# Row statistics by squares on ScalarE, centred output weights, and a flat order of all engines

## The edit

Mean and variance are no longer made with `bn_stats` in the third phase. The rows of the output weights are centred once on the chip, so that y has mean zero. ScalarE takes the sums of squares with an activation and its accumulator (y, x1, f2), one of its copies the mean of the rows of x, and VectorE's product in `ffn_out` gives the sum of f2. Epsilon goes in as a bias. The residual is one fused operation, and `t1` is gone. Mean squares over a head lose their scaling operation. The loops that ordered each engine's list (`lead_step`, `chunk_step`, `tail_step`, `end_step`) are replaced by one flat list of calls for each engine; this changes the order in all phases, that of the loads too.

```diff
+            def y_squares(n):
+                act.wait_ge(s["ymm"], n + 1)
+                act.wait_ge(s["r1"], n)
+                for j in range(2):
+                    last = act.activation(squares[:, j, :], y_bank(n)[:, D * j:D * j + D], ACT.Square, bias=eps_root[:, :], scale=1.0 / ROOT,
+                                          accum_out=sums[:, 0, j:j + 1])
+                last.then_inc(s["y_sums"], 1)
+
+            def x_means(n):
+                act.wait_ge(s["x_in"], 32 * n + 32)
+                act.wait_ge(s["xT"], n)
+                for j in range(2):
+                    last = act.activation(xn2[:, j, :], x_in[:, j, :], ACT.Copy, scale=-1.0 / D, accum_out=shift[:, 0, j:j + 1])
+                last.then_inc(s["x_mean"], 1)
+                act.wait_ge(s["x_mean"], 2 * n + 1)
+                act.activation(shift[:, 1, :], shift[:, 0, :], ACT.Identity, bias=eps_root[:, :], scale=1.0 / ROOT).then_inc(s["x_mean"], 1)
+
+            def x_squares(n):
...
+                for j in range(2):
+                    last = act.activation(xn2[:, j, :], x1[:, n % 2, j, :], ACT.Square, bias=shift[:, 1, j:j + 1], scale=1.0 / ROOT,
+                                          accum_out=sums[:, 1, j:j + 1])
+                last.then_inc(s["x_sums"], 1)
+
+            def f_squares(n):
...
+                for j in range(2):
+                    last = act.activation(t3[:, j, :], f2[:, j, :], ACT.Square, bias=shift[:, 3, j:j + 1], scale=1.0 / ROOT,
+                                          accum_out=sums[:, 2, j:j + 1])
+                last.then_inc(s["f_sums"], 1)
...
-            def row_stats(n, i, name, src, eps, normed):
-
-                dve.wait_ge(s[normed], n * 1)
-                dve.wait_ge(s[name], n * 3)
-                for j in range(2):
-                    last = nc.vector.bn_stats(bn[:, i, j, :], src[:, j, :])
-                last.then_inc(s[name], 1)
-                dve.wait_ge(s[name], n * 3 + 1)
-                for j in range(2):
-                    last = nc.vector.bn_aggr(mv[:, i, j, :], bn[:, i, j, :])
-                last.then_inc(s[name], 1)
-                dve.wait_ge(s[name], n * 3 + 2)
-                nc.vector.tensor_scalar(ve[:, i].rearrange("p (j o) -> p j o", o=1), mv[:, i, :, 1:2], eps, None,
-                                        ALU.add).then_inc(s[name], 1)
...
+            def wo_centred():
...
+                    last = nc.vector.tensor_scalar(w["o"][:, h, :], w["o"][:, h, :], wo_mv[:, h, 0:1], None, ALU.subtract)
+                last.then_inc(s["wo_steps"], 1)
 
             def residual(n):
-                dve.wait_ge(s["r1"], n * 1 + 1)
-                dve.wait_ge(s["x1"], n * 1)
-                row_norm(n, 0, t1, y_bank(n)[:, :].rearrange("p (j c) -> p j c", j=2), "t1")
-                dve.wait_ge(s["t1"], n * 1 + 1)
+                dve.wait_ge(s["r1"], n + 1)
                 dve.wait_ge(s["x_in"], n * 32 + 32)
                 dve.wait_ge(s["y_out"], max(n - 1, 0))
-                nc.vector.tensor_tensor(x1[:, n % 2], t1, x_in, ALU.add).then_inc(s["x1"], 1)
+                for j in range(2):
+                    last = nc.vector.scalar_tensor_tensor(x1[:, n % 2, j, :], y_bank(n)[:, D * j:D * j + D], rs[:, 0, j:j + 1],
+                                                          x_in[:, j, :], ALU.mult, ALU.add)
+                last.then_inc(s["x1"], 1)
...
-                nc.vector.scalar_tensor_tensor(f2, th, 1.0, bank[6][:, :].rearrange("p (j c) -> p j c", j=2),
-                                               ALU.add, ALU.mult).then_inc(s["f2"], 1)
+                for j in range(2):
+                    last = nc.vector.scalar_tensor_tensor(f2[:, j, :], th[:, j, :], 1.0, bank[6][:, D * j:D * j + D],
+                                                          ALU.add, ALU.mult, accum_out=f_total[:, 0, j:j + 1])
+                last.then_inc(s["f2"], 1)
+                dve.wait_ge(s["f2"], 3 * n + 1)
+                nc.vector.tensor_scalar(shift[:, 3, :], f_total[:, 0, :], -1.0 / (D * ROOT), 2 * math.sqrt(EPS) / ROOT,
+                                        ALU.mult, ALU.add).then_inc(s["f2"], 1)
+                nc.vector.tensor_scalar(shift[:, 2, :], f_total[:, 0, :], -1.0 / D, None, ALU.mult).then_inc(s["f2"], 1)
...
-            for n in range(-213, 28):
-                lead_step(n)
-                chunk_step(n)
-                tail_step(n)
-                end_step(n)
+            a_row_stats(0, 0); a_row_stats(0, 1); a_first(); gates_prepared(); a_row_stats(1, 0); a_conv(0, 0); a_row_stats(1, 1); a_conv(0, 1)
...
```

The first loads, in order, before: x rows of batch 0 (first half), constants, x rows (second half), Wv, small vectors, gate weights, x rows of batch 1, then Wq, Wk, Wo, Wr and the two feed-forward weights. After:

```diff
+            rows_of(0, 0); rows_of(0, 1); weight_load(0); small_load(); wv_load(); rows_of(1, 0); consts_load(); weight_load(1); weight_load(2)
+            weight_load(3); weight_load(4); toep_in(0); rows_of(1, 1); toep_in(1); weight_load(5); wgate_load(); rows_of(2, 0); toep_in(2)
```

More of the change, by code:

```diff
@@ L27 @@
+import math
 from contextlib import ExitStack
@@ L197, in build @@
         rs_a = sb("rs_a", [P, M_TILES])
-        v_c, vp, S, rest, ut, ov, o1, o2, osq, o_n, oT, k_tok = (take(U, DK) for _ in range(12))
-        x_in, t1, xn2, th, f2, t3, y_out = (take(2, D) for _ in range(7))
+        wo_stats = sb("wo_stats", [P, HALVES, 6])
+        wo_mv = sb("wo_mv", [P, HALVES, 2])
+        v_c, vp, S, rest, ut, ov, o1, o2, o_n, oT, k_tok = (take(U, DK) for _ in range(11))
+        osq = take(U, DK + 1)
+        x_in, squares, xn2, th, f2, t3, y_out = (take(2, D) for _ in range(7))
         v_o = take(U, DK)
@@ L203, in build @@
         xf = take(HALVES, B, C + 1)
-        bn, mv, ve, rs = take(3, 2, 6), take(3, 2, 2), take(3, 2), take(3, 2)
+        sums, rs, shift, f_total = take(3, 2), take(3, 2), take(4, 2), take(1, 2)
         assert high[0] <= A_V + A_T
@@ L243, in slot_of @@
             return n % RING
[L245 to L252, removed]
         HALF_PAIRS = TILES // 4
@@ L299, in rows_of, with consts_load, wv_load, small_load @@
                 sp.dma_start(xa2[b % 2][:, 4 * h:4 * h + 4], xam[b][:, 4 * h:4 * h + 4]).then_inc(rows_in_sem(b, h), 16)
[L301 to L309, removed]
-                sp.dma_start(w[key][:, :, :], src.rearrange("(h p) d -> p h d", p=P)).then_inc(s["weights_in"], 16)
-            def load(g):
+            def consts_load():
+                sp.dma_start(cst[:, :], consts).then_inc(s["consts_in"], 16)
+            def wv_load():
+                sp.dma_start(w["v"][:, :, :], wv.rearrange("(h p) d -> p h d", p=P)).then_inc(s["wv_in"], 16)
+            def small_load():
+                sp.dma_start(small[:, :], smalls).then_inc(s["small_in"], 16)
+            def wgate_load():
+                sp.dma_start(w_gate[:, :, :], wgate.rearrange("(h p) d -> p h d", p=P)).then_inc(s["wgate_in"], 16)
+            def weight_load(i):
+                key, src = (("q", wq), ("k", wk), ("o", wo), ("r", wr), ("fk", wfk), ("fv", wfv))[i]
+                sp.dma_start(w[key][:, :, :], src.rearrange("(h p) d -> p h d", p=P)).then_inc(s["weights_in"], 16)
+            def toep_in(g):
+                if g < NB:
+                    sp.wait_ge(s["toep_zero" if g < NB // 2 else "toep_zero_late"], 1)
+                else:
+                    sp.wait_ge(s["fir_mm"], (g - NB + 1) * PER)
                 for h in range(2):
@@ L331, in v_store @@
                             s["vb_odd_stored" if b % 2 else "vb_even_stored"], 16)
[L333 to L347, removed]
-            def window_in(m):
-                if m >= N:
-                    return
+            def window_in(m):
+                if m == 0:
+                    for par in ("even", "odd"):
+                        sp.wait_ge(s[f"xT_{par}_stored"], 16 * 2)
+                        sp.wait_ge(s[f"vb_{par}_stored"], 64 * 2)
+                    sp.wait_ge(s["fir_mm"], TILES // 2)
                 if m >= 2:
@@ L457, in solved_in, with beta_store @@
                         sp.dma_start(Y_tok4[rows, n % 2, :, HALF * half:HALF * half + HALF], src).then_inc(landed, 16)
[L459 to L462, removed]
+            def beta_store(pr):
+                if pr == 0:
+                    sp.wait_ge(s["beta_T"], PAIRS)
                 for q in range(4):
@@ L476, in _ @@
[L476 to L506, removed]
@@ L577, in _, with constants_set, toep_clear @@
         def _(pool):
-            pool.memset(neg_half[:, :], -0.5).then_inc(s["half_set"], 1)
-            pool.memset(powers[:, 0], 0.5).then_inc(s["half_set"], 1)
-            pool.memset(powers[:, 1], -0.5).then_inc(s["half_set"], 1)
-            for i in range(2):
-                pool.memset(xnT2[i][:, :, 0:PAD], 0.0).then_inc(s["pads_set"], 1)
-            pool.memset(vT[:, :, 0:C], 0.0).then_inc(s["pads_set"], 1)
-            half8 = neg_half[:, 0:U].rearrange("p (a u) -> p a u", a=1)
-            pool.memset(toep[:, 0:2], 0.0).then_inc(s["toep_zero"], 1)
-            pool.wait_ge(s["half_set"], 3)
+            def constants_set():
```

(128 more changed lines are left out.)

988 lines of the change are left out of this document (235 added, 753 removed), and 2 rows, old and new, of the table s.

## The computation

```python
def _layernorm(x, axis=-1, eps=1e-05):
    m = jnp.mean(x, axis=axis, keepdims=True)
    v = jnp.var(x, axis=axis, keepdims=True)
    return (x - m) / jnp.sqrt(v + eps)

# attention block: q, k, v projections, short convolutions with silu, delta rule by chunks,
# three causal FIR filters (3, 15, 63 taps) on v, a softmax gate that mixes the five paths
o = probs[..., 0:1] * local_s + probs[..., 1:2] * local_m + probs[..., 2:3] * local_l + probs[..., 3:4] * delta_out + probs[..., 4:5] * v_direct
o = _rmsnorm(o, norm_w)
return o.reshape(b, l, H * DV) @ Wo.T

# feed-forward block
xr = mu_r * x + (1.0 - mu_r) * x_prev
xk = mu_k * x + (1.0 - mu_k) * x_prev
r = jax.nn.sigmoid(jnp.einsum('btc,dc->btd', xr, W_r))
k = jnp.einsum('btc,dc->btd', xk, W_k)
k_act = jnp.square(jax.nn.relu(k))
out = r * jnp.einsum('btc,dc->btd', k_act, W_v)

x = x + _layernorm(_L0_attn_ref(_layernorm(x, axis=-1), ...), axis=-1)
x = x + _layernorm(_L0_ffn_ref(_layernorm(x, axis=-1), ...), axis=-1)
```

## Baseline

| | |
|---|---|
| time, median of 3 | 599.62 us (598.64 to 608.35) |
| profiled execution, span | 599.7 us |
| PE busy | 503.0 us (84%) |
| DVE busy | 455.0 us (76%) |
| ACT busy | 275.1 us (46%) |
| POOL busy | 328.0 us (55%) |
| chain that ended last | PE 25%, SPq 19%, POOL 16%, DMA 12%, DVE 12%, issue 12%, ACT 3% |

### Profiler output for the unedited kernel

One profiled execution on the slowest core, in us unless ns is written; L12 is line 12 of the kernel. 1 busy time (PEld: TensorE's weight loads), 2 busy tenths in 40 slices (PEclk: granted clock), 3 DMA queues, 4 the chain that ended last, 5 costly groups with the idle time before them and its releaser, 6 DMA issues.

```text
span 599.7 us, 23531 instructions
## 1 busy us (share of the span) xinstructions
PE 503.0 (84%) x9580; PEld 403.9 (67%) x9580; DVE 455.0 (76%) x1177; ACT 275.1 (46%) x688; POOL 328.0 (55%) x404
## 2 busy tenths in 40 slices
PE   3788859989998888699997979979788888898873
PEld 2666747757777667578876757867667667777652
DVE  5888684647787736868996898969668877988872
ACT  5788881114455535243652535445335323454211
POOL 6975105863226714673551678435677746664532
PEclk9999978999998978899998999989869998999998
DMA  9839347798333634414444433444333434432101
GB/s 287 227 79 274 119 135 179 182 216 193 61 65 66 150 62 81 80 33 92 72 88 83 80 69 59 110 92 80 68 63 61 104 69 78 88 76 63 37 17 35
DMA packets 155705, 61.09 MB, mean 102 GB/s; under 512 B 125008, under 2 KB 147408, under 8 KB 155600
## 3 DMA queue, kind: packets, MB, share of 16 engines
q1 hardware_dynamic: 155600, 59.61, 45.5%
HBM read 40.62 MB, written 18.95 MB: 99 GB/s over the span
## 4 chain that ended last, share of the span: by engine, by line
PE 25%; SPq 19%; POOL 16%; DMA 12%; DVE 12%; issue 12%; ACT 3%; POOLq 0%; DVEq 0%; ACTq 0%
PE bank L1887 5%; PE bank L1806 5%; PE bank L2030 4%; POOL seq L598 3%; SPq L457 3%; SPq L407 3%; DMA arena<-xnT_scratch 3%; DMA gram_scratch<-arena 3%; POOL seq L694 3%; POOL seq L692 2%; SPq L440 2%; POOL arena L703 2%; PE bank L1923 2%; SPq L419 2%; DVE arena L1469 2%
## 5 line engine op out<-in xcount | busy, mean ns | idle before, releaser
L703 POOL TENSOR_TENSOR arena<-arena,neg_half 128x2 f32<-128x2 f32 (+1 forms) x64 | 61.2, 957 | 130.3 <-DVE arena L1464 71.7
L1355 DVE SCALAR_TENSOR_TENSOR arena<-bank,small,arena 128x256 f32<-128x256 f32 x192 | 91.0, 480 | 11.9 <-ACT arena L963 7.4
L620 POOL TENSOR_TENSOR seq<-seq 128x256 f32<-128x256 f32 x32 | 23.3, 727 | 72.0 <-DVE seq L1329 45.4
L963 ACT ACTIVATE arena<-bank,small 128x256 f32<-128x256 f32 x64 | 30.0, 469 | 57.2 <-PE bank L1887 57.1
L1329 DVE TENSOR_TENSOR seq<-bank,seq 128x384 f32<-128x384 f32 x64 | 34.7, 555 | 27.3 <-PE bank L1806 23.4
L1806 PE MATMUL bank<-arena 128*64 128x192 f32 x512 | 48.5, 337 | 2.5 <-DMA arena<-fms 1.2
L650 POOL TENSOR_TENSOR arena<-seq,powers 128x16 f32<-128x16 f32 x16 | 46.9, 2930 | 0.0
L1887 PE MATMUL bank<-arena,w_k 128*128 128x268 f32 x128 | 39.1, 444 | 8.2 <-DMA arena<-xnT_scratch 8.2
L1806 PEld LDWEIGHTS bank<-arena 128*64 128x64 f32 x512 | 35.5, 139 | 12.6 <-issue 3.6
L2065 PE MATMUL bank<-seq,w_fk 128*128 128x256 f32 x128 | 35.1, 422 | 7.8 <-DVE seq L1507 7.7
L2030 PE MATMUL bank<-w_fv,seq 128*128 128x256 f32 x128 | 35.0, 420 | 1.8 <-issue 1.5
(11 more groups left out here) (174 smaller groups left out, 1343.3 us busy)
## 6 DMA issues: line engine op xcount, KB each, us to landing
arena<-v_scratch SPq DMA_DIRECT2D x64, 128.0 KB, 3.2
arena<-fl SPq DMA_DIRECT2D x32, 192.0 KB, 6.2
arena<-fms SPq DMA_DIRECT2D x32, 192.0 KB, 6.9
arena<-xnT_scratch SPq DMA_DIRECT2D x32, 134.0 KB, 2.7
gram_scratch<-arena SPq DMA_DIRECT2D x32, 128.0 KB, 2.4
arena<-x SPq DMA_DIRECT2D x32, 128.0 KB, 2.9
out<-arena SPq DMA_DIRECT2D x32, 128.0 KB, 2.4
xnT_scratch<-seq SPq DMA_DIRECT2D x2, 1027.0 KB, 6.8
```

Source lines behind the costliest of these rows:

```text
L703: pool.tensor_tensor(dst, src, half8 if k == U else neg_half[:, 0:k], ALU.pow).then_inc(s[dst_sem], 1)
L963: act.activation(cv[:, t], proj_bank(m, t)[:, 0:B * (C + PAD)].rearrange("p (b t) -> p b t", b=B)[:, :, PAD:], ACT.Copy, scale=conv_w[:, 1 ...
L1355: nc.vector.scalar_tensor_tensor(cv[:, t], ps[:, :, j:j + C], conv_w[:, 1 - t // 2, t % 2, j:j + 1], cv[:, t], ALU.mult, ALU.add).then_inc ...
```

## Measured

Run time went down by 4.2%.

The changed kernel took 576.91 us (median of 4 runs, 572.68 to 581.68); the kernel before, with one run more on the same chip, 601.27. Ratio 0.958, 95% interval 0.953 to 0.964: 4.2% faster, some 25 us of 599.6. The ratio takes the fast runs alone, without the slowest of each kernel (581.68 and 608.35 us). The profiled execution took 572.68 us, with a span of 570.9.

What follows compares the result with a forecast made beforehand. TensorE was taken to bound most of the kernel, VectorE close behind, and the chain of chunks the end. With 8 to 12 us among the chunks and 3 to 5 in the last stretch, 600 less 15 gave 585 us, range 570 to 601.

Steps and rivals of the forecast that it cites:

- TensorE bounds the chunks and VectorE is close behind: Middle of the chunks: TensorE busy 54.6 of 60 us, VectorE 50.5, ScalarE 29.1; TensorE and VectorE alternately hold each other up.
- VectorE is relieved by some 70 us, ScalarE takes 4 us a chunk: Each chunk: some 4.4 us net leave VectorE, 70 us in all; ScalarE gets nine passes, 4 us, and has room.
- VectorE's saving shows where TensorE waits for it: 8 to 12 us: Among the chunks, ahead of x's transposes (8.9 us) and feed-forward products (5.2): 8 to 12 us of waits won.
- The new order of the first two phases: 0 to 2 us either way, as TensorE has little slack: First two phases: constants arrive later, but TensorE has little slack between; 0 to 2 us either way.
- 3 to 5 us in the last stretch: Last stretch: statistics, fused residual and new order shorten a chunk's chain, hops to ScalarE and GpSimd's power stay; 3 to 5 us won.
- The way it could have ended on the other side: squares in ScalarE's list ahead of copies that TensorE waits for, 614 us: Chunks: three squares ahead of copies lose 1 us each chunk, 614 us; chance of slower by over 2% 0.12.

## Review

### Why the prediction was right in its range and sign, and wrong in two steps

The main cause: the gain of 4.2% comes in two pieces. The first phase's new order is worth 1.2% by itself (587.67 us with it alone). The rest, some 3%, is there only when the new statistics and the new order of the chunks come together: the statistics alone made the kernel 1.4% slower (603.97 us), the full new order with the old statistics left it where it was (598.46 us), and both together took 576.91 us. TensorE's idle time among the chunks shows the same: 43.3 us before, 44.3 with the statistics alone, 46.2 with the order alone, 32.5 with both.

- *TensorE bounds the chunks and VectorE is close behind.* Right. TensorE was busy for 55 of 60 us before and after. In 240 to 540 us it had been idle for 39 us, and that was nearly all there was to win there; what came on top is the granted clock.
- *VectorE is relieved by some 70 us, ScalarE takes 4 us a chunk.* ScalarE: right, 275.1 to 335.5 us, 3.8 a chunk. VectorE: 51.4 us, not 70. The statistics are gone nearly as counted, but operations that had not been touched became longer by some 16 us (last section).
- *VectorE's saving shows where TensorE waits for it: 8 to 12 us.* The size was not far off, 15.2 us between the first and last chunk in the traces, but the step failed as a cause, and that its size came near is in part luck. In the old order 62 us less VectorE work gave no gain at all: the calls behind the statistics stood where a VectorE that did them itself had needed them, and now waited 37 us for the round trip over ScalarE and GpSimd, where it had been 8. Put back into the new order as work that nobody waits for, 38 us of VectorE time cost 8 us. So the saving is worth about a fifth of its length, and only under an order made for it. With the new order and the old statistics the kernel took 27.6 us more than with both, and VectorE's longer work makes some 12 of these (an estimate at that price). The larger part comes from the statistics' no longer standing in VectorE's list as steps that wait and are waited for, or from the pairing of the lists with them. With the residual in two steps again the kernel took 0.5% more, which is within noise; which of the other links carries it was not taken apart.
- *The new order of the first two phases: 0 to 2 us either way, as TensorE has little slack.* Wrong, and the largest miss: 8.6 us in the traces, 7 us as timed with that order alone. In 10 to 70 us TensorE, VectorE and ScalarE had been busy for 82, 80 and 77% and each waited for another; three engines that wait for one another near 80% have slack. Afterwards the three run at 94 to 100% between 20 and 40 us. The late constants did cost: TensorE's first transpose starts at 9.7 us instead of 8.8, and more than that was won back behind it.
- *3 to 5 us in the last stretch.* 2.2 us behind the last turn of o.
- *The way it could have ended on the other side: squares in ScalarE's list ahead of copies that TensorE waits for, 614 us.* That did not happen in the change's own order. It did in kind in another: with the means of x moved up to 13 calls earlier in the old order, ScalarE stood 30.9 us for a load and the kernel took 624.23 us.

The forecast was a gain of 15 us, and some 25 came. What is missing is about the size of the first phase, which was written off. That the estimate of 585 us was only 8 us off rests on the chunks, where a gain near the forecast size came from a cause that gives nothing alone.

The Trainium skill ("PSUM — Partial Sum Buffer", Engine vs sequencer instructions) says that the queues of ScalarE, VectorE and GpSimd are strictly first in, first out. The trace agrees: in the kernel with the means of x called too early, ScalarE waited 11.8 us at that call for a load, while the feed-forward output whose squares stood behind it in the list had been ready for over 11 us.

### What to carry to other kernels

Work that is moved from a busy engine to an idle one need not save anything by itself, and here did not: it adds a round trip, and in lists that are worked through in order every call behind it has to move too. Change the work and the order together. Runs of either alone tell what each gives by itself, but they do not tell what both give: here each looked useless. And read each phase's busy shares one by one: in the first phase three engines of one pipeline all showed about 80%, and a new order alone gained 7 us there; among the chunks, where TensorE was at 87% in 240 to 540 us, a new order alone gained nothing.

### What the hardware showed that was not expected

VectorE's operations on two operands in SBUF grew from 0.42 us to as much as 1.75 when they began during certain operations of GpSimd. The difference of neighbouring tokens (L1156, 128x256) in the changed kernel, and VectorE and GpSimd around 384 us:

```profile
L1156 DVE TENSOR_TENSOR seq<-arena x32: 382/425/1754, 239.3 to 554.6; 128x256 f32<-128x256 f32 x32
```

```profile
383.82 2.69 DVE L1156 TENSOR_TENSOR seq<-arena 128x256 f32<-128x256 f32 x2
386.42 0.41 DVE L1078 TENSOR_TENSOR arena<-arena,bank 128x256 f32<-128x256 f32 x1
```

```profile
383.49 1.06 POOL L533 TENSOR_TENSOR arena<-arena,gates 128x512 f32<-128x512 f32 x1
384.62 1.60 POOL L536 TENSOR_TENSOR arena<-arena,fir 128x512 f32<-128x512 f32 x1
```

Two operations of 0.42 us took 2.69 together and ended 0.3 us after GpSimd's addition. Of the 32, the eight that began while a 128x512 operation of GpSimd's `direct` ran (L533, L536) took 1.0 to 1.75 us; three that began shortly before one kept 0.42, and so did those that met its powers. In the kernel before the longest of the 32 was 0.68 us. The token mixes (x64) grew on average from 502 to 594 ns, with the median as before.

This is why VectorE's busy time fell by 51 us and not by 70. By the groups of both traces some 67 us left it (an estimate from their sums) and some 16 came back: 7.6 in the differences (12.7 to 20.3 us), 5.6 in the token mixes (29.5 to 35.1), 3.5 in the normalisations of x1 and f2 (24.6 to 28.1). It comes with the order and not with the statistics: with the new order and the old statistics the differences took 18.8 us, with the old order and the new statistics 12.6.

The Trainium skill ("SBUF — State Buffer", Who interferes with whom) says that a VectorE instruction with two SBUF inputs contends with a GpSimd instruction that reads SBUF, that the contention is an exclusive lock, and that the order of issue decides which of the two blocks. The trace agrees for the 128x512 operations: only differences that began second grew, and they ended some 0.3 us after GpSimd's. It does not agree for GpSimd's powers, which read SBUF too and ran for 1.6 to 2.9 us: the differences that began inside them kept 0.42 us.

An accumulator on ScalarE is a second instruction of 0.19 us behind each pass (0.08 us on VectorE), 24.5 us for 128 passes. Not all of that is added time, as neighbouring instructions overlap: a square of f2 starts at 388.99 us and takes 0.51, its read starts at 389.41, and the next square at 389.50; without a read, the pass behind the one of 0.46 us at 390.47 starts at 390.83, 0.10 us before that one ends. So a read costs some 0.1 us, 13 of ScalarE's 60 us more (an estimate).
